# First-layer attention scores in pairs on two row halves of TensorE, with three transposed inputs moved within their ticks and a second buffer of rotated keys

### Which function is being tuned?

```python
def reference(x, ctx_1024, ...):
    # block 1: 16 heads of 16; of 361 scores per query the 32 largest are kept
    Q, K, V = heads(LN(x) @ Wq.T + bq), heads(ctx @ Wk.T + bk), heads(ctx @ Wv.T + bv)
    scores = einsum('bhsd,bhnd->bhsn', Q, K) / sqrt(16)
    top, idx = top_k(scores, 32)
    x = x + merge(softmax(top) @ V[idx]) @ Wo.T + bo
    # block 2: mixture of 8 experts (hidden 352), two per token, and a shared expert
    x = x + moe_forward(LN(x), ...)
    # block 3: plain attention on the same context, q and k rotated (rope)
    x = x + cross_attention(LN(x), ctx_1024, ctx_1024, ...)
    # block 4: linear layer on inputs and weights rounded to a 6-bit grid in blocks of 32
    x = x + quantised_linear(LN(x))
    return x
```

### What was edited?

1. First-layer score tiles hold rows of four heads instead of eight: a group of four heads is 64 of the 128 contraction rows, so a tile uses one half of the rows of the array. Tiles 2i and 2i+1 belong to groups on the lower and the upper half and are issued one behind the other in one tick (k % 4 == 2), into the two banks `S0a` and `S0b`; before, one was issued in each of two ticks. Tile 12 gathers the last 16 rows of all four groups and takes two matmuls on the whole array.
2. Both exponentials of a pair (ScalarE) stand in one tick; there are four buffers `E` instead of two.
3. Heads come in another order, so the weighted sums of a quad of heads are issued behind tiles 3, 9, 11 and 12, before behind 3, 6, 9 and 12. `wo0` and `bv0` are reordered to match.
4. GpSimd writes masked queries of 4 x 100 columns per half instead of 8 x 100, and a small operand for tile 12.
5. The transposes of the first four experts' inputs (`xeT0`), and the transposes and projection of the second layer's queries (`xn2T`, `q1`), move from the middle of their ticks to the end, and on ScalarE likewise; `xeT1` is read at the start of tick 15's work, and in tick 15 TensorE does the tick's work ahead of the first expert matmuls.
6. The rotated keys `K1` have two buffers and are added in tick 18 instead of tick 26.

```diff
+HPG = 4
+NGR = NH // HPG
+GP = HPG * HD
+GROWS = HPG * TOK
+PIECES = GROWS // P
+REST = GROWS - PIECES * P
+HALF = 2 * PIECES
+QUADS0 = [(0, 4, 1, 5), (8, 12, 9, 13), (2, 6, 10, 14), (3, 7, 11, 15)]
+QUAD0_OF = {3: 0, 9: 1, 11: 2, 12: 3}
...
-        QB0 = [sb(f"QB0_{h}", [P, (H0_COLS, H1_COLS)[h]]) for h in (0, 1)]
+        QB0, QL0 = sb("QB0", [P, KC, GROWS]), sb("QL0", [P, KC, NGR * REST])
-        K1 = sb("K1", [P, KC, KEYS])
+        K1 = [sb(f"K1_{q}", [P, KC, KEYS]) for q in (0, 1)]
-        E = [sb(f"E{n}", [P, KEYS]) for n in range(2)]
+        E = [sb(f"E{n}", [P, KEYS]) for n in range(4)]
...
+        def place_of(t):
+
+            return 2 * (t // HALF) + t % 2, t % HALF // 2
...
-            def scores0(b, t):
-                if t in (0, SEAM):
-                    pe.wait_ge(qb0_ready, b.n(KC, 2 if t else 1))
-                wait(pe, e0_ready, b.n(NT, t - 1))
-                wait(pe, s0_read, b.n(NT, t - 1))
-                scores(S0[alt(b, t)], QB0, K0[b.par], t).then_inc(s0_full, 1)
+            def scores0(b, tiles):
+                for t in tiles:
+                    if t in (0, HALF):
+                        pe.wait_ge(qb0_ready, b.n(KC, 2 if t else 1))
+                    wait(pe, e0_ready, b.n(NT, t - 1))
+                    wait(pe, s0_read, b.n(NT, t - 1))
+                for t in tiles:
+                    ps, K = S0[alt(b, t)], K0[b.par]
+                    if t == NT - 1:
+                        for c in range(KC):
+                            last = mm(ps[0:LAST_ROWS, 0:KEYS], QL0[:, c, :], K[:, c, :], start=(c == 0), stop=(c == KC - 1))
+                    else:
+                        g, piece = place_of(t)
+                        c, p0 = g // 2, g % 2 * GP
+                        last = mm(ps[0:P, 0:KEYS], QB0[p0:p0 + GP, c, piece * P:(piece + 1) * P], K[p0:p0 + GP, c, :])
+                    last.then_inc(s0_full, 1)
...
-            def weighted(b, t, C, PT, V, full):
-
-                for q in quads_of(t):
+            def weighted(b, t, C, PT, V, full, quads, heads):
+
+                for q in quads:
                     for c, (_, kn) in enumerate(KCH):
-                        for j in range(PER_Q):
-                            h = q * PER_Q + j
+                        for j, h in enumerate(heads[q]):
...
-                    weighted(b, t, C0, PT0, V0, c0_full)
+                    weighted(b, t, C0, PT0, V0, c0_full, [QUAD0_OF[t]] if t in QUAD0_OF else [], QUADS0)
...
-                scores(s1_bank(st, t), QB1, K1, t).then_inc(s1_full, 1)
+                scores(s1_bank(st, t), QB1, K1[b.par], t).then_inc(s1_full, 1)
...
-                    if k in (14, 15):
-                        half = k - 14
-                        bank, ps = ((A, PA), (B, PB))[half]
...
+                    if k == 15:
+                        experts_in(st, 1)
...
-                    if k % 4 in (2, 3):
-                        t = 2 * (k // 4 + 1) + k % 4 - 2
+                    if k % 4 == 2:
                         if k // 4 == NG - 1:
-                            t -= 2 * NG
                             if prep:
                                 A.wait_read(pe, st, "k0b")
-                                scores0(prep, t)
-                        elif att0 and t < NT:
-                            scores0(att0, t)
+                                scores0(prep, (0, 1))
+                        elif att0:
+                            t = 2 * (k // 4 + 1)
+                            scores0(att0, range(t, min(t + 2, NT)))
+                    work(st, k)
                     if mid and k == FIRST_UP:
                         expert_up(st, 0)
-                    work(st, k)
...
+                    if mid and k == FIRST_UP - 1:
+                        experts_in(st, 0)
+                    if mid and k in (23, 24):
+                        second_norm(st, k)
...
-                wait(act, w0_ready, b.n(NT, t - 1))
-                nc.scalar.activation(E[q][0:n, :], S0[q][0:n, 0:KEYS], ACT.Exp, bias=nb0_of(t)).then_inc(e0_ready, 1)
+                wait(act, w0_ready, b.n(NT, t - 2 if t < 3 else t - 3))
+                nc.scalar.activation(E[ebuf(b, t)][0:n, :], S0[q][0:n, 0:KEYS], ACT.Exp, bias=nb0_of(t)).then_inc(e0_ready, 1)
...
-                    if k % 4 in (1, 2) and att0 and 2 * (k // 4) + k % 4 - 1 < NT:
-                        exp_all(att0, 2 * (k // 4) + k % 4 - 1)
+                    if k % 4 == 1 and att0:
+                        for t in range(k // 4 * 2, min(k // 4 * 2 + 2, NT)):
+                            exp_all(att0, t)
...
+            def by_group(c, q):
+
+                return nc.gpsimd.tensor_tensor(QB0[:, c, :].rearrange("p (h n) -> p h n", h=HPG), q.unsqueeze(1).to_broadcast([P, HPG, TOK]),
+                                               groupmask[:, 0:HPG].unsqueeze(2).to_broadcast([P, HPG, TOK]), ALU.mult)
...
                             for h in range(KC):
                                 by_head(QB1, h, QR[:, 0, h, :], qb1_ready)
-                                nc.gpsimd.tensor_tensor(K1[:, h, :], KP[:, h, :], KS[:, h, :], ALU.add).then_inc(k1_ready, 1)
+                        if k == 18:
+                            wait(gp, s1_full, mid.n(NT, -NT))
+                            linked(chain[0])
+                            for h in range(KC):
+                                nc.gpsimd.tensor_tensor(K1[mid.par][:, h, :], KP[:, h, :], KS[:, h, :], ALU.add).then_inc(k1_ready, 1)
...
-                            by_head(QB0, h, QT[:, h, :], qb0_ready)
+                            if h:
+                                for c in range(KC):
+                                    rest_rows(c, QT[:, c, :])
+                            by_group(h, QT[:, h, :]).then_inc(qb0_ready, 1)
```

More of the change, by code:

```diff
@@ L128, in attention_ffn_kernel @@
         ident16 = sb("ident16", [P, P], BF16)
-        headmask = sb("headmask_sb", [P, HPC])
+        headmask, groupmask = sb("headmask_sb", [P, HPC]), sb("groupmask_sb", [P, HPG + KC * NGR])
         rope_c, rope_s = sb("rope_c_sb", [P, KEYS]), sb("rope_s_sb", [P, KEYS])
@@ L185, in attention_ffn_kernel @@
         H2 = sb("H2", [P, NE * NHC, TOK], BF16)
-        WQW = [x.rearrange("p c k -> p (c k)")[:, 0:KC * DM] for x in (KP[:, :, :], KS[:, :, :], K1[:, :, :])]
+        WQW = [x.rearrange("p c k -> p (c k)")[:, 0:KC * DM] for x in (KP[:, :, :], KS[:, :, :], K1[1][:, :, :])]
         WQW.append(H2[:, :, :].rearrange("p c n -> p (c n)")[:, 0:2 * KC * DM].bitcast(F32))
@@ L283, in alt, with ebuf @@
             return (b.par + t) % 2
-        EARLY = [("wq0", W["wq0"]), ("wk0", W["wk0"]), ("wv0", W["wv0"]), ("bq0", bq0), ("bk0", bk0), ("ident", ident), ("headmask", headmask)]
+        def ebuf(b, t):
+            return (b.par + t // 2) % 2 * 2 + t % 2
+        EARLY = [("wq0", W["wq0"]), ("wk0", W["wk0"]), ("wv0", W["wv0"]), ("bq0", bq0), ("bk0", bk0), ("ident", ident), ("headmask", headmask), ("groupmask", groupmask)]
         LATE = [("wo0", W["wo0"]), ("wq1", W["wq1"]), ("wk1", W["wk1"]), ("wv1", W["wv1"]),
@@ L511, in weighted0 @@
                 if b:
-                    if 0 in quads_of(t):
+                    if QUAD0_OF.get(t) == 0:
                         wait(pe, cx0_ready, b.n(1))
-                    if t == 0:
                         if not st.batch(1):
@@ L531, in weighted1 @@
                     T.wait_read(pe, st, ("pt1", t))
-                    weighted(b, t, C1, PT1, V1, c1_full)
+                    weighted(b, t, C1, PT1, V1, c1_full, quads_of(t), [range(q * PER_Q, (q + 1) * PER_Q) for q in range(NQ)])
             def scores1(st, t):
@@ L569, in expert_down, with experts_in, second_norm @@
                     last.then_inc(B.full, 1)
+            def experts_in(st, half):
+                mid = st.batch(1)
+                bank, ps = ((A, PA), (B, PB))[half]
+                bank.wait_free(pe, st, f"xeT{half}")
+                pe.wait_ge((xe0_ready, xe1_ready)[half], mid.n(1, 1))
+                o = ps[:, :].bitcast(BF16)
+                for e in range(EH):
+                    for c in range(KC):
+                        n = e * KC + c
+                        last = nc.tensor.transpose(o[:, n * TOK:(n + 1) * TOK], XE[:, half * EH + e, c * P:(c + 1) * P],
+                                                   ident16[0:TOK, 0:TOK])
+                last.then_inc(bank.full, 1)
+            def second_norm(st, k):
+                mid = st.batch(1)
+                if k == 23:
+                    pe.wait_ge(xn_ready[2], mid.n(1, 1))
+                    transposed(A, PA, st, "xn2T", XN[2])
+                if k == 24:
+                    A.wait_read(pe, st, "xn2T")
+                    A.wait_free(pe, st, "q1")
+                    for m in range(KC):
+                        last = project(lambda c: XNT[2][:, c, :], lambda c: W["wq1"][:, c, m * P:(m + 1) * P], PA[:, m * TOK:(m + 1) * TOK])
+                    last.then_inc(A.full, 1)
             def work(st, k):
@@ L660, in work @@
```

(56 more changed lines are left out.)

### Where does the old version spend its time?

The page is one execution under the profiler, slowest core; times in us unless marked ns, Lnnn a source line. Parts: engine busy times, 40 slices in busy tenths (PEclk is TensorE's granted clock), DMA queues, the critical chain, the costliest instruction groups (busy, mean ns, idle before and its releaser), DMA issues.

```text
span 1198.1 us, 26004 instructions
## 1 busy us (share of the span) xinstructions
PE 1016.4 (85%) x8388; PEld 698.1 (58%) x8388; DVE 1020.5 (85%) x3185; ACT 758.8 (63%) x1690; POOL 759.6 (63%) x1096
## 2 busy tenths in 40 slices
PE   4668788989989998988989998998989899888873
PEld 3335566666656666665656666665666666555642
DVE  3889898989899898989989898898989898996333
ACT  2655567576766667675766767575676767666641
POOL 3735654676767757675766767576776767665651
PEclk9879899999999999999999999999999999999997
DMA  6500000001000000100000000100000010000000
GB/s 205 170 2 29 17 24 23 17 14 36 14 20 29 21 17 16 34 14 23 27 21 30 14 23 15 30 20 21 29 20 18 14 36 14 7 26 8 13 8 7
DMA packets 25839, 33.83 MB, mean 28 GB/s; under 512 B 3394, under 2 KB 23146, under 8 KB 25706
## 3 DMA queue, kind: packets, MB, share of 16 engines
q1 hardware_dynamic: 25706, 32.18, 8.8%
HBM read 22.97 MB, written 1.64 MB: 21 GB/s over the span
## 4 chain that ended last, share of the span: by engine, by line
PE 56%; DVE 21%; issue 11%; ACT 6%; POOL 5%; DMA 0%; SPq 0%; POOLq 0%; DVEq 0%; another core or an unknown queue 0%; ACTq 0%
PE PA L424 16%; PE PB L424 9%; DVE V L1091 9%; PE TB L461 8%; PE S L424 7%; DVE R L1112 7%; PE C L424 5%; PE S0a L424 4%; PE S0b L424 4%; ACT XE L839 2%; POOL XN L1164 2%; DVE nb L1021 2%; PE PA L485 1%; DVE stats L927 1%; POOL rstd L1160 1%
## 5 line engine op out<-in xcount | busy, mean ns | idle before, releaser
L1112 DVE MATCH_REPLACE8 R<-V,R 128x361 f32<-128x361 f32 (+1 forms) x624 | 319.6, 520 | 0.0
L1091 DVE MAX8 V<-R 128x8 f32<-128x361 f32 (+1 forms) x624 | 301.3, 521 | 2.5
L1183 POOL TENSOR_TENSOR WT<-E,ER 128x361 f32<-128x361 f32 (+1 forms) x208 | 198.6, 956 | 131.3 <-ACT ER L762 131.3
L740 ACT ACTIVATE PT<-TB 128x384 f32<-128x384 f32 (+1 forms) x416 | 198.8, 478 | 109.8 <-PE TB L461 109.3
L424 PE MATMUL S<-K,QB 128*128 128x361 f32 (+1 forms) x424 | 166.0, 479 | 14.5 <-POOL K L1227 11.6
L1021 DVE TENSOR_REDUCE nb<-S 128x1 f32<-128x361 f32 (+1 forms) x196 | 101.9, 520 | 86.9 <-PE S L424 86.9
L461 PE MATMUL TB<-ident_sb,WT 128*128 128x128 f32 (+1 forms) x624 | 107.5, 282 | 27.1 <-POOL WT L1183 25.4
L762 ACT ACTIVATE ER<-R,nb 128x361 f32<-128x361 f32 (+1 forms) x208 | 123.0, 594 | 1.5 <-DVE R L1112 1.5
L901 ACT ACTIVATE E<-S,nb 128x361 f32<-128x361 f32 (+1 forms) x196 | 110.4, 563 | 14.8 <-DVE nb L1021 13.3
L461 PE MATMUL TB<-ident_sb,E 128*128 128x128 f32 (+1 forms) x624 | 105.2, 278 | 12.9 <-issue 5.5
L1197 POOL TENSOR_SCALAR nb<-V 128x1 f32<-128x1 f32 (+1 forms) x208 | 38.0, 192 | 119.6 <-DVE V L1091 105.2
(11 more groups left out here) (165 smaller groups left out, 2184.1 us busy)
## 6 DMA issues: line engine op xcount, KB each, us to landing
ctxT<-in_ctxT SPq DMA_DIRECT2D x32, 361.0 KB, 3.2
KS<-KP SPq DMA_DIRECT2D x32, 180.5 KB, 2.2
PT<-in_w_up SPq DMA_DIRECT2D x4, 704.0 KB, 5.8
PT<-in_w_down SPq DMA_DIRECT2D x8, 256.0 KB, 3.7
Xin<-in_x SPq DMA_DIRECT2D x16, 100.0 KB
QR<-QR SPq DMA_DIRECT2D x32, 50.0 KB, 1.8
out<-X SPq DMA_DIRECT2D x16, 100.0 KB
PT<-in_w_down SPq DMA_DIRECT2D x8, 96.0 KB, 3.9
```

The lines of the kernel that those rows point to most:

```text
L740: last = nc.scalar.activation(dst, src, func if bias is None else ACT.Identity, **({} if bias is None else {"bias": bias}))
L1091: ins = nc.vector.max(out=V8[0:n, q, r, :], in_=src)
L1112: ins = nc.vector.match_replace(out=r_of(t)[0:n, :], in_to_replace=V8[0:n, q, r, :], in_values=src, imm_value=GONE)
L1183: nc.gpsimd.tensor_tensor(WT[q][0:n, 0:KEYS], E[q][0:n, :], ER[q][0:n, :], ALU.subtract).then_inc(w0_ready, 1)
```

### How fast was the old version?

| what | value |
|---|---|
| median of 3 runs | 1200.12 us |
| the profiled execution's own time | 1199.89 us |
| its span | 1198.1 us |
| TensorE (PE) matmul busy | 1016.4 us, 85% |
| VectorE (DVE) busy | 1020.5 us, 85% |
| ScalarE (ACT) busy | 758.8 us, 63% |
| GpSimd (POOL) busy | 759.6 us, 63% |
| chain that ended last | PE 56%, DVE 21%, issue 11%, ACT 6%, POOL 5% |

### Faster or slower?

New time over old: 1.0127, so slower.

The changed kernel took 1217.22 us (median of 6 runs, 1211.31 to 1225.12); the kernel before took 1200.88 us beside it. The ratio is 1.0127, with a 95% interval of 1.0078 to 1.0176: slower by about 15 us, where 48 us less was forecast. The profiled execution took 1221.16 us, its span is 1218.9 us.

What follows compares the result with a forecast made beforehand. TensorE (roughly ticks 5 to 19) and VectorE (elsewhere) were taken to share the bound. About 4.1 us per step off TensorE, perhaps 3.1 allowed by VectorE, over 15.5 steps gave 48 us less: 1152 us, range 1130 to 1176.

Steps and rivals of the forecast that it cites:

- work issued ahead of the transposes would cover about 1 us of the wait for the scaled experts' inputs: In TensorE's half of a step: work now issued ahead largely covers the 1.30 us wait for XE, about 1 us.
- act in VectorE's half and bring little: Outside roughly ticks 5 to 19, where VectorE sets the pace: later normalised inputs were to bring little; no size given.
- the two row halves run together: Score tiles in ticks 6, 10, 14 and 18: halves of the array overlap, 2.4 us instead of 5.7, 3.3 less.
- the size of this on TensorE: Four pairs in ticks 6, 10, 14, 18: 3.3 us less per step, minus a guessed 0.8 us for shape changes.
- VectorE's idle time allowed 3.1 of the 4.1 us per step: Per step, VectorE's idle 4.8 us was to let perhaps 3.1 of the 4.1 us off TensorE count.
- The rival that was named: TensorE: half-array matmuls neither overlap nor hold the clock, reordering gains only 3 us; about +12 us, 1212 us; slower 0.05.
- the second buffer of rotated keys: Rotated keys added earlier, in VectorE's half of the step: claimed to bring little; no size given.
- the quad of weighted sums that moves: One quad of weighted sums leaves tick 18 for tick 0, taking 0.64 us per step off TensorE's half.

### Why was the prediction wrong?

The main cause of the slowdown is the move of three transposed inputs to the ends of their ticks, and of these the experts' inputs above all. With all three put back and everything else of the change kept, the kernel took 1180.4 us, 1.4% under the kernel before instead of 1.3% above it. Between the two ratios, 1.0127 and 0.9862, lie 2.65%, about 32 us (37 us between the medians); putting the experts' inputs back alone gained 26 us, the second norm and queries alone 8 us. Put into the kernel before by themselves, the moves made it 4.4% slower (1250.4 us).

- Step that failed: that work issued ahead of the transposes would cover about 1 us of the wait for the scaled experts' inputs. What was put ahead waits for ScalarE too, and its read of a bank and its exponential stand behind the same four scalings (1.59 us in the chain). TensorE's wait for those inputs (before, 11.0 us in the 600 us from 300 to 900 us, called "in 600" below) did vanish, but it moved to the transposes of the attention weights (1.8 us at the longest, 19.9 us in 600, of which 16.2 are left with the second norm put back), and the experts' inputs, transposed later, then held up the first expert matmuls (11.7 us in 600, before 3.4). Putting these transposes back alone brought 1191.2 us. Leaving them late but letting ScalarE do its exponential before the scalings cut the wait from 16.2 to 2.5 us in 600 and the time from 1209.0 to 1192.8 us, which shows that ScalarE's queue made it.
- Step that failed: that the later second norm and queries "act in VectorE's half and bring little". ScalarE came to stand at the read of the late queries, so the exponential of tile 12, the pair of score tiles that needs it, and the last linear layer behind the pair came late, and VectorE waited 21.6 us in 600 for that layer, before 5.0. With the experts' inputs already back, putting these back too gained from 1191.2 to 1180.4 us. Put back alone they gained less, to 1209.0 us from 1217.2: the wait for that layer fell to 11.2 us in 600, but VectorE's wait for second-layer scores grew from 32.6 to 43.3.
- Right: the two row halves run together. A pair takes 0.81 us to the start of the next instruction; a full-array tile 0.61, a lone half-array tile 0.80. Issued in separate ticks, so that nothing overlapped, the same half-array tiles took the kernel from 1180.4 to 1226.4 us; at most some 22 of these 46 us go with a lower granted clock (0.938 against 0.954, an estimate).
- Roughly right: the size of this on TensorE. Forecast were 3.3 us for four pairs, less 0.8 us for changes of shape, so 2.5. With about 0.1 us lost ahead of a pair (three transposes take 0.42 us to the start of a pair, to that of a full tile 0.33 in the kernel before), four take 4 x 0.9 = 3.6 us, against about 5.7 before, so 2.1 us. The Trainium skill, page "TensorEngine Tiling (Array Packing)", section "Tiling Modes", says that changing the mode drains the engine, with no price; the trace agrees that a change costs, with 0.70 instead of 0.61 us for the full tile ahead of a half-array one, and does not show the draining itself.
- Step that failed: that VectorE's idle time allowed 3.1 of the 4.1 us per step forecast for TensorE. Without the moves the kernel gained 1.4%, or some 16.6 us, over 15.5 steps 1.1 us each. Part of the rest went into a new wait: the pair of tick 26 stands ahead of the last linear layer, and VectorE waited 10.0 us in 600 for it, before 5.0. With that pair behind the layer the wait fell to 4.5 us and the time to 1173.2 us, 2.15% under the kernel before, 1.7 us per step. VectorE still waits 27.9 us in 600 for second-layer scores there, before 42.8; what keeps these late was not taken apart. Its two waits together roughly follow the times: 54.2 us in 600 in the changed kernel, 47.8 in the kernel before, 39.2 with the three inputs put back, 32.4 with that pair moved as well.
- The rival that was named, half-array tiles that do not overlap and a granted clock that falls, gave 1212 us, near the measured 1217.2. That is luck: the pairs overlap, and the clock did not fall in the full steps, where from 300 to 900 us it was 0.99, before 0.98. Runs at an equal mean clock (0.956 to 0.960) took 1211.3 to 1213.5 us, of the kernel before 1195.6 to 1207.0.
- Small and not settled: the second buffer of rotated keys. Alone it gave 1195.9 us (ratio 0.9934 to 0.9987); taken out of the kernel with the inputs put back, 1183.4 us, not to be told from 1180.4. The share of the new order of heads, forecast at 0.64 us per step for the quad of weighted sums that moves, was not measured by itself, since the grouping of the tiles fixes it.

### What carries over to other kernels?

On an engine that issues in program order, moving an instruction behind others removes its wait only if the others do not wait for the same engine; look up what stands ahead in the releaser's queue (here four scalings ahead of an exponential), and what the late instruction's own readers then hold up. The converse holds as well: an instruction that is ready early is worth most right ahead of a wait, and moving it back uncovers that wait. Packing two half-height matmuls pays only when they really stand side by side: here a pair saved about 0.3 us and a lone half cost about 0.3 us against full tiles.

### What did the runs show that was not expected?

- A float32 matmul with 64 contraction rows and 361 columns on half the array took longer than one with 128 rows on the whole array: 0.80 against 0.61 us to the start of the next instruction, in 65 of 83 cases from 300 to 900 us of the kernel with the pairs split. In 8 cases it was 1.50 us, at a low granted clock (0.50 to 0.53 in 3 us around each of six of them), and in 8, ahead of an instruction that also has 64 rows, 0.71 us; so about 0.1 us of the 0.80 goes with the change back to the whole array. In a pair the second record of a tile starts 0.38 us after its first (497.76 - 497.38); for a full tile both records together take 0.61. Why the half is slower beyond that was not found.
- The three moves cost 2.65% beside the pairs (ratios 1.0127 and 0.9862) and 4.4% in the kernel before. The second key buffer explains a small part: in the kernel before with that buffer the moves cost 3.9% (1.0349 and 0.996, 1243.1 and 1195.9 us). The rest was not taken apart.
- Two pairs in equal positions of their ticks want opposite places: behind the tick's work in tick 26 (1180.4 to 1173.2 us), ahead of it in tick 18 (1173.2 against 1187.5 us when it was moved behind).
